# Attention with a projection woven in: the weighted sums move ahead of the projection's matmuls in three of four sub-slots

**Profile.** The page is one execution under the profiler, slowest core; times in us unless marked ns, Lnnn a source line. Parts: engine busy times, 40 slices in busy tenths (PEclk is TensorE's granted clock), DMA queues, the critical chain, the costliest instruction groups (busy, mean ns, idle before and its releaser), DMA issues. The chain is left out here.

```text
span 3536.9 us, 65428 instructions
## 1 busy us (share of the span) xinstructions
PE 3315.7 (94%) x25288; PEld 1731.0 (49%) x25288; DVE 2195.5 (62%) x4099; ACT 1794.7 (51%) x2126; POOL 1852.7 (52%) x2065
## 2 busy tenths in 40 slices
PE   0899999999999999999999489999899999999999
PEld 0345555554555455555554245555455555554443
DVE  8377777777777777777777657776355555542311
ACT  3267767777767777777667421221244555552000
POOL 2266667666766767676666312222365555541422
PEclk9999999999999999999999689999999999999999
DMA  4011111111111111111111435553322222313533
GB/s 178 24 40 49 44 49 44 50 44 50 44 50 44 53 47 45 49 43 43 37 39 40 154 108 167 167 167 132 108 78 96 102 96 98 106 72 124 197 143 137
DMA packets 198225, 297.02 MB, mean 84 GB/s; under 512 B 33276, under 2 KB 147964, under 8 KB 196894
## 3 DMA queue, kind: packets, MB, share of 16 engines
q1 hardware_dynamic: 193246, 276.05, 24.0%
q10 hardware_dynamic: 4608, 16.78, 1.2%
q0 software_dynamic: 64, 0.01, 0.0%
HBM read 141.71 MB, written 100.67 MB: 69 GB/s over the span
## 5 line engine op out<-in xcount | busy, mean ns | idle before, releaser
L696 POOL TENSOR_TENSOR elo<-e,ehi 128x1024 f16<-128x1024 f32 x256 | 607.9, 2375 | 530.3 <-ACT ehi L558 530.3
L608 DVE TENSOR_REDUCE nmax<-ring_ps 128x1 f32<-128x512 f32 x1024 | 686.6, 688 | 313.8 <-PE ring_ps L432 287.9
L491 PE MATMUL proj_ps<-xnT,wqk 128*128 128x512 f16 x3072 | 749.1, 380 | 3.3 <-DVE xnT L659 2.5
L552 ACT ACTIVATE e<-st_ps,exp_scale 128x1024 f32<-128x1024 f32 x512 | 570.5, 1114 | 350.4 <-PE st_ps L452 293.4
L558 ACT ACTIVATE ehi<-st_ps,exp_scale 128x1024 f16<-128x1024 f32 x512 | 569.8, 1113 | 125.4 <-PE ctx_ps L472 123.1
L491 PEld LDWEIGHTS proj_ps<-xnT,wqk 128*128 128x128 f16 x3072 | 299.1, 97 | 373.6 <-issue 6.6
L1442 PE MATMUL f_ps<-wT,fxT 128*128 128x512 f16 x1920 | 435.5, 381 | 3.0 <-DMA fxT<-xT_scratch 3.0
L469 PE MATMUL ctx_ps<-v_sb,ehi 128*128 128x65 f16 x4096 | 375.3, 193 | 24.2 <-DVE sums L641 14.8
L452 PE MATMUL st_ps<-qs,ks 98*128 98x512 f16 x1024 | 392.0, 383 | 2.4 <-ACT ehi L558 2.3
L432 PE MATMUL ring_ps<-ks,qs 96*128 96x512 f16 x1024 | 389.0, 380 | 1.8 <-DVE nmax L608 1.5
L469 PEld LDWEIGHTS ctx_ps<-v_sb,ehi 128*128 128x128 f16 x4096 | 299.1, 98 | 181.8 <-DVE sums L641 72.2
(11 more groups left out here) (235 smaller groups left out, 4756.9 us busy)
## 6 DMA issues: line engine op xcount, KB each, us to landing
fxT<-xT_scratch SPq DMA_DIRECT2D x64, 512.0 KB, 3.5
qs<-qk_hl SPq DMA_DIRECT2D x768, 32.0 KB, 1.9
ks<-qk_hl SPq DMA_DIRECT2D x768, 32.0 KB, 1.9
ctx_scratch<-ctx SPq DMA_DIRECT2D x64, 256.0 KB, 2.5
ct<-ctx_scratch SPq DMA_DIRECT2D x32, 512.0 KB, 4.7
xb<-in_L_attn_a_x_dram SPq DMA_DIRECT2D x32, 512.0 KB, 4.4
x_scratch<-xb SPq DMA_DIRECT2D x32, 512.0 KB, 2.6
xT_scratch<-xT SPq DMA_DIRECT2D x32, 512.0 KB, 3.1
```

Of the source, the lines that this page charges most:

```text
L491: mm = pe.matmul(proj_ps[:], wqk[:, wp, c, H * qk + P * g:H * qk + P * g + P], xnT[:, b % 2, xp, c, :], start=(n == 0), stop=(n == 23))
L552: nc.scalar.activation(e32[:, half], st_ps[:, half], ACT.Exp, scale=exp_scale[:, 0:1]).then_inc(e32_done, 1)
L608: dve.tensor_reduce(nmax[:, h % 2, c:c + 1], ring_ps[:, ring_max(h, c) % 2, :], AX.X, ALU.max, negate=True).then_inc(ring_free, 1)
L696: nc.gpsimd.tensor_tensor(elo[:, h % 2, 2:4, :], e32[:, 1], ehi[:, h % 2, 2:4, :], ALU.subtract).then_inc(elo_pool, 1)
```

**Starting point.**

| what | value |
|---|---|
| median of 3 runs | 3538.57 us (3536.8 to 3539.32) |
| profiled execution, its own time | 3538.65 us |
| span of its profile | 3536.9 us |
| TensorE matmul busy | 3315.7 us (94%) |
| VectorE busy | 2195.5 us (62%) |
| GpSimd busy | 1852.7 us (52%) |
| ScalarE busy | 1794.7 us (51%) |
| TensorE busy in 920 to 1160 us (inside the attention's slots) | 237.49 of 240 us, granted clock 1.00 |

**Reference program.**

```python
x = x + attn_a(layernorm(x), qkvw, qkvb, ow, ob)     # x: 8 x 512 x 1024, fp32

qkv    = x @ qkvw + qkvb                              # 1024 -> 3 * 1024
q, k, v: 8 batches x 32 heads x 512 x 32
scores = einsum('bhqd,bhkd->bhqk', q, k) / sqrt(32)
probs  = softmax(scores)
ctx    = einsum('bhqk,bhkd->bhqd', probs, v)
out    = ctx @ ow + ob
```

**Patch.** In sub-slots 1, 2 and 3 `weighted` is called ahead of the projection's matmuls; in sub-slot 0 it stays behind them. In sub-slot 1 the row transposes (`max_rows`) are now the last thing of the sub-slot, behind both. No instruction is added or taken away, and the other engines' programs are as they were.

```diff
                                 max_scores(s + 2, c)
                                 scores(s, c)
+                                if c:
+                                    weighted(s - 2, c)
                                 for f in fills.get((s, c), []):
                                     unit(*f)
+                                if c == 0:
+                                    weighted(s - 2, c)
                                 if c == 1:
                                     max_rows(s + 1)
-                                weighted(s - 2, c)
```

**Outcome.** New time over old: 0.9954, so close to no change.

The kernel with the change takes 3521.92 us (median of 5 runs, 3519.77 to 3522.31), beside 3537.82 us for the kernel before in the same comparison. The ratio is 0.9954, with a 95% interval of 0.9939 to 0.9968: faster by 15.9 us.

A forecast was written before the change was run, and what follows sets the result against it. TensorE was taken to bound the attention's slots, busy for 237.49 of 240 us. One term, 62 x 0.32 = 20 us less, gave 3519 us, with 3509 to 3532 as the range.

The forecast's parts named there:

- The main cause: Sub-slot 4, once a group: TensorE's wait for VectorE's copy out of the bank goes, 62 x 0.32 = 20 us.
- The size of the wait: Weighted sum of sub-slot 4: 0.53 us after the scores' matmul, 0.21 us where nothing holds it; real loss 0.32 us.
- The other waits stay: Waits where sub-slot 15 has no projection and VectorE also takes statistics of x stay; no size given.
- earlier second exponential: ScalarE's second exponential starts earlier, but TensorE does not wait for it: worth nothing.
- The way to slower: Row transposes directly before next row-maximum matmul: 0.21 us in each of 256 heads, 54 us on, 20 off, about 3572.

**Why the prediction was right, and the term that it missed.**

**The main cause.** 3519 us were forecast and 3521.92 measured, 15.9 us less than the kernel before. TensorE goes through sub-slots, 16 to a group of four heads; each has matmuls of scores and a piece of a weighted sum, and, in most groups, 12 of them also have six projection matmuls. Once in each group TensorE waited for VectorE's copy out of the one bank of weighted sums. That was in sub-slot 4, which has no projection to cover the copy, because the weighted sum of sub-slot 3 came behind six projection matmuls. With the sum ahead of those matmuls the bank is full six matmuls earlier, the copy runs under the projection and ends 0.25 us before TensorE asks (some 0.1 us was forecast), and sub-slot 4 takes 0.67 us in place of 0.98. In 61 groups that is 19.3 us. (The prediction counted 62; the first group has no weighted sum there yet.) With the order changed only in the last sub-slot of each slot (c = 3) the kernel took 3518.59 us beside 3538.49, the whole gain and a little more; with it changed only in those with c = 1 and 2 it took 3540.88 us, and sub-slot 4 kept its 0.98 us. With the sum ahead of only the last of the six matmuls 13.7 us were won: one matmul's 0.21 us out of the 0.32 in each group.

**The size of the wait, right.** The prediction took 0.32 us an event, from the distance between two matmuls' starts (0.53 us where TensorE waited, 0.21 us where it did not), and not the 0.64 us that the profile records for such a wait. The sub-slots got 0.32 us shorter. The weight loads of sub-slot 4, before and after:

```profile
917.96 0.10 PEld L469 LDWEIGHTS ctx_ps<-v_sb,ehi 128*128 128x128 f16 x1 [0.64 <-DVE sums L641]
```

```profile
1025.36 0.10 PEld L469 LDWEIGHTS ctx_ps<-v_sb,ehi 128*128 128x128 f16 x1
```

The record counts from the moment when the weight load could have run ahead under the matmul before it; the half of it that lies under that matmul costs nothing. The Trainium skill says in "TensorE: Matmul & The Clock Gate", section "Step-by-step: what each phase is for", that weight loads are pulled ahead of matmuls in flight. The traces agree: where nothing holds it, the weight load of the weighted sum starts with the scores' matmul in front of it (both at 1025.36 in the kernel after), 0.21 us before its own matmul. This is also why the recorded wait is a poor price: some 39 us of it went in sub-slot 4, where 19.3 us of time were won.

**"The other waits stay", wrong, and the term that was mis-sized.** The prediction let the waits of sub-slot 0 behind VectorE's statistics of x stay as they were, at a cost of 0. They cost 3.1 us more: 0.12 us in each of 25 groups, and 0.06 in one. The step that failed is that it looked at the waits only for the emptied bank of sub-slot 3, and not at what moving the weighted sum with c = 1 does to VectorE. The row transposes, in the sub-slot with c = 1, came behind the projection and ahead of the weighted sum; they now come behind both, directly before the next row-maximum matmul. Their copy on VectorE was therefore still going on when that matmul was done: the row maximum began 0.55 us after the matmul's start, in place of 0.41. Where VectorE then has the statistics as well, it is the engine that ends last, with the same 3.10 us to the copy of the sums, and TensorE pays 0.12 to 0.13 of the 0.14 us. In the groups from 2 to 60 without statistics sub-slot 0 takes 1.95 us in both kernels, so there the delay is lost. With the order changed for c = 1 and 2 alone, sub-slot 0 behind statistics lost 3.2 us; with it changed for c = 3 alone, nothing. Of the sub-slots ahead of that wait, 14 and 15 (c = 2 and 3) have no projection and so no new order: it is the order in sub-slot 13 (c = 1) that does it. No run moved the row transposes by themselves; that it is they, and not the sum's own earlier place, is read from the two timelines.

**The rest.** 20 us less were forecast, 15.9 measured. In groups 0 to 61 the trace has -19.3 for sub-slot 4, +3.1 for sub-slot 0 behind statistics, +0.9 for one stretch of six projection matmuls in group 61 that ran at a granted clock of 0.50 throughout, and +0.2 for all the others. Group 61 has no statistics, and its sub-slot 0 takes from 1.95 to 3.67 us in the five traces; no run shows whether the change lengthens it. The others hold small opposite terms, which no run here takes apart.

**ScalarE, right.** The prediction gave its earlier second exponential no worth. Before, that exponential waited for the weighted sums, and TensorE's scores for the exponential, by these lines of the kernel before (total us, times, longest):

```profile
ACT ehi L558 <- PE ctx_ps L472: 123.1, 251, 0.8
...
PE st_ps L452 <- ACT ehi L558: 2.3, 2, 1.3
```

The first is gone from the list of waits of the kernel after, but TensorE had almost nothing to win from it. The run with c = 1 and 2 alone changed, in which ScalarE's wait is down to 48.3 us, won nothing.

**The way to slower, not taken.** Row transposes directly before the next row-maximum matmul were feared to cost TensorE 0.21 us in each head. Sub-slots 1, 5 and 13, where they stand so behind a projection, got shorter by 0.014 us, and those behind them, 2, 6 and 14, longer by 0.010 to 0.013 us. What the transposes' new place did cost came by way of VectorE.

**What to carry to other kernels.**

Price a wait of TensorE by the distance from matmul start to matmul start, against a place where nothing holds it; the recorded idle time of the weight load was twice the cost here. When one engine has to empty a buffer that the next one wants back, put the work that needs neither behind the last write, not ahead of it: it then covers the emptying. And move only the block that the wait hangs on; the same move in sub-slots where nothing waited cost 3 us, because the row transposes that it displaced reached another engine later.

**What the runs showed of the hardware.**

VectorE's first operation on the row parts (line 615, then 618), four elements a partition, usually takes 0.17 us. In the kernel after it took over 0.4 us in 68 of its 256 times, in the kernel before in 10. All these cases overlap one GpSimd subtraction that began before them, and end within hundredths of a microsecond after it. The change made such holds longer rather than more frequent: over 0.2 us were 73 before and 76 after. The groups of instructions of the kernel before and of the kernel after (busy us and mean ns behind the first bar):

```profile
L615 DVE TENSOR_SCALAR nrow<-nmax 128x4 f16<-128x4 f32 x256 | 56.3, 220 | 8.7
```

```profile
L618 DVE TENSOR_SCALAR nrow<-nmax 128x4 f16<-128x4 f32 x256 | 79.3, 310 | 8.7
```

The timeline of the kernel after, in a sub-slot 7:

```profile
916.22 1.16 POOL L756 TENSOR_TENSOR qk_hl<-stage,qk_hl 128x512 f16<-128x512 f32 x1
...
916.72 0.68 DVE L618 TENSOR_SCALAR nrow<-nmax 128x4 f16<-128x4 f32 x1
```

GpSimd's operation ends at 917.38, VectorE's at 917.40. The Trainium skill has this in "SBUF — State Buffer", section "Who interferes with whom": a pair of SBUF ports is shared by the two engines, and when a VectorE operation uses both of its ports (the page counts `tensor_scalar` among those that can), whichever engine issues first holds the pair for its whole instruction and the other is blocked. The trace agrees, with 24 to 30 ns from GpSimd's end to VectorE's in the 68 cases, though no record shows which mode the operation ran in. It cost next to nothing here: 61 of the 68 lie in sub-slot 7, and the next slot's first weighted sum stands behind a projection there; sub-slot 8 got longer by 0.005 us, 0.3 us in all. The run with the order changed for c = 3 alone has the same 61 and is the fastest of all.
